# Experts of a transformer tower: a table per pick without adding, and the second product's weights kept in SBUF

### What does this kernel compute?

```python
# second layer (the first is alike: gelu gates, K = 3, E = 15)
t = _rmsnorm(x, norm_scale)
g = t @ gate_w.T + gate_b
vals, idx = jax.lax.top_k(gf, K)
w = jax.nn.softmax(vals, axis=-1)
combine = jnp.zeros((T, E), dtype=tf.dtype).at[jnp.arange(T)[:, None], idx].add(w)
h1 = jnp.einsum('th,efh->tef', tf, w1) + b1          # first product, 256 -> 2 * 256
h = _swiglu(h1)
hw = h * combine[:, :, None]
out = jnp.einsum('tef,ehf->th', hw, w2) + combine @ b2   # second product, 256 -> 256
return x + out.reshape(B, S, H)
```

### What does the change do?

Each token's picks now go to tables of their own (three or four, one per pick), each row of which is written once, with no adding, through a second list of indices, `tocols`; the two tables are no longer zeroed. Empty slots get an index out of bounds, and gather and scatter skip it. The waits between scatters go, and the result has eight buffers. The second product's weights of all experts (3.9 and 8.4 MB) are loaded during routing into `wd`, which stays in SBUF; TensorE reads the tile's expert number into a register ahead of each first product and takes the weights at an address computed from it. The tile's own load shrinks to 515 KB, and is requested one step earlier. The stages behind load and add one table per pick.

```diff
 routing_phase
+            sp.dma_start(wd[:], m.A["down"]).then_inc(wd_in, 16)
-            sp.wait_ge(zeroed, 1)
-            for q in range(2):
-                sp.dma_start(m.sums[q].rearrange("(p n) d -> p (n d)", p=P), zero[:]).then_inc(cleared, 16)
-            sp.dma_start(m.table[NT * TS:], zero[:, 0:D]).then_inc(cleared, 16)
...
-            own(V.scalar_tensor_tensor(idcols[:], pid[:, 0, 0:M], -1.0, lost[:], ALU.add, ALU.add))
+            V.tensor_scalar(lost[:], pid[:, 0, 0:M], 0.0, NOWHERE, ALU.is_equal, ALU.mult)
+            for k in range(1, K):
+                last = V.tensor_scalar(past[k - 1][:], pid[:, 0, 0:M], k * m.NTOK + 0.5, -float(m.NTOK), ALU.is_ge, ALU.mult)
+            own(last)
+            own(V.scalar_tensor_tensor(place[:], pid[:, 0, 0:M], -1.0, lost[:], ALU.add, ALU.add))
+            V.tensor_copy(tocols[:], place[:])
+            before = place
+            for k in range(1, K):
+                own(V.tensor_tensor(token[:] if k < K - 1 else idcols[:], before[:], past[k - 1][:], ALU.add))
+                before = token
 experts_phase
-    R = 4
+    R, RY = 4, 8
-    WC = KC * 2 * F + KC * D + 6
+    WC = KC * 2 * F + 6
-        y = [sb(f"y{r}", [ETILE, D]) for r in range(R)]
+        y = [sb(f"y{r}", [ETILE, D]) for r in range(RY)]
...
             def load(i, r):
-                free(sp, y_ps, t - 3)
+                free(sp, mid_ready, t - 3)
...
+            for r in range(R):
+                nc.gpsimd.memset(xg[r][:], 0.0).then_inc(x_set, 1)
+            pool.wait_ge(x_set, R)
             def gather(t):
                 free(pool, xt_ps, t - 3)
-                nc.gpsimd.indirect_dma_start(xg[t % R][:], None, m.table,
-                                             bass.IndirectOffsetOnAxis(idcols[:, t:t + 1], 0)).then_inc(x_in[t % R], 16)
+                nc.gpsimd.indirect_dma_start(xg[t % R][:], None, m.table, bass.IndirectOffsetOnAxis(idcols[:, t:t + 1], 0),
+                                             bounds_check=m.NTOK - 1, oob_is_err=False).then_inc(x_in[t % R], 16)
             def scatter(t):
                 pool.wait_ge(y_ready, t + 1)
-                if t >= 2:
-                    pool.wait_ge(y_out[(t - 2) % R], 16 * ((t - 2) // R + 1))
-                nc.gpsimd.indirect_dma_start(m.sums[t % 2], bass.IndirectOffsetOnAxis(idcols[:, t:t + 1], 0), y[t % R][:], None,
-                                             compute_op=ALU.add).then_inc(y_out[t % R], 16)
+                nc.gpsimd.indirect_dma_start(m.picked, bass.IndirectOffsetOnAxis(tocols[:, t:t + 1], 0), y[t % RY][:], None,
+                                             bounds_check=m.K * m.NTOK - 1, oob_is_err=False).then_inc(y_out[t % RY], 16)
...
+            def expert_of(i, r):
+                return pe.value_load(te[0:1, bass.ds(R * i + r, 1)], min_val=0, max_val=E - 1)
-                    last = nc.tensor.matmul(py[q][:, 0, 0:D], mid[q][:, f], down(r, f), start=f == 0, stop=f == KC - 1)
+                    last = nc.tensor.matmul(py[q][:, 0, 0:D], mid[q][:, f], wd[:, bass.ds(e, 1), f * D:(f + 1) * D].rearrange(
+                        "p o d -> p (o d)"), start=f == 0, stop=f == KC - 1)
...
+                    behind = (i, r - 1) if r > 0 else (i - 1, R - 1)
+                    e = None if first and r == 0 else expert_of(*behind)
                     up_products(i, r)
-                    if not (first and r == 0):
-                        down_products(*((i, r - 1) if r > 0 else (i - 1, R - 1)))
+                    if e is not None:
+                        down_products(*behind, e)
...
-                free(act, y_out[r], 16 * i)
-                A_(y[r][:], py[q][:, 0, 0:D], ACT.Copy, scale=wcols[:, t:t + 1]).then_inc(y_ready, 1)
+                free(act, y_out[t % RY], 16 * (t // RY))
+                A_(y[t % RY][:], py[q][:, 0, 0:D], ACT.Copy, scale=wcols[:, t:t + 1]).then_inc(y_ready, 1)
 Combine.add, and output_phase alike
-        own(self.nc.vector.tensor_tensor(rows, rows, self.yg[q][:, 0], ALU.add))
-        self.nc.vector.tensor_tensor(rows, rows, self.yg[q][:, 1], ALU.add).then_inc(self.added, 1)
+        for k in range(K - 1):
+            own(self.nc.vector.tensor_tensor(rows, rows, self.yg[q][:, k], ALU.add))
+        self.nc.vector.tensor_tensor(rows, rows, self.yg[q][:, K - 1], ALU.add).then_inc(self.added, 1)
```

More of the change, by code:

```diff
@@ L42 @@
 LIMIT = 7.0
+NOWHERE = 1048576.0
 LN2_HIGH = 0.693359375
@@ L713, in __init__ @@
         self.A = {k[3:]: v for k, v in A.items() if k.startswith(f"m{n}_")}
[L714 to L717, removed]
+        self.NTOK = self.NT * self.TS
+        self.table = nc.dram_tensor(f"moe{n}_rows", (self.NTOK, D), F32).ap()
+        self.rows = self.table.rearrange("(t p) d -> t p d", p=self.TS)
+        self.picked = nc.dram_tensor(f"moe{n}_picked", (picks * self.NTOK, D), F32).ap()
+        self.by_pick = self.picked.rearrange("(k n) d -> k n d", k=picks)
 def moe0_input_phase(nc, h, ident, m, lg):
@@ L991, in add, with routing_phase @@
             "p (t d) -> p t d", t=w), h[:, 2 * g:2 * g + w, :], ALU.add).then_inc(self.b_done, 1)
-def routing_phase(nc, h, ident, m, lg, comb, te, idcols, wcols):
+def routing_phase(nc, h, ident, m, lg, comb, te, idcols, tocols, wcols, wd):
     E, K, M, C, TS, NT = m.E, m.K, m.M, m.C, m.TS, m.NT
@@ L1011, in routing_phase @@
         hot_p, hot_t = sb("hot_p", [TS, NT, K, ETILE]), sb("hot_t", [TS, NT, K, 2, M])
-        ratio, spare, lost = sb("ratio", [TS, NT, K]), sb("spare", [ETILE, 1]), sb("lost", [ETILE, M])
-        zero = sb("zero", [P, m.NR * D // P])
-        count, tok = sb("count", [TS, ETILE]), sb("tok", [TS, NT])
+        ratio, lost, past = sb("ratio", [TS, NT, K]), sb("lost", [ETILE, M]), [sb(f"past{k}", [ETILE, M]) for k in range(K - 1)]
+        place, token = sb("place", [ETILE, M]), sb("token", [ETILE, M])
+        zero = sb("zero", [B, D])
+        count, tok = sb("count", [TS, ETILE]), sb("tok", [TS, NT, K])
         e5 = sb("e5", [TS, 5, E])
         ti = sb("ti", [TS, E], I32)
-        tef, cmp = sb("tef", [1, M]), sb("cmp", [1, M, E])
+        tef = sb("tef", [1, M])
+        cmp = hot_p[0:1].rearrange("p t k e -> p (t k e)")[:, 0:M * E].rearrange("p (m e) -> p m e", e=E)
         desc, real, padslot = sb("desc", [TS, E]), sb("real", [TS, NT]), sb("padslot", [TS, NT, K])
@@ L1027, in routing_phase @@
             "mask_ready", "rank_ps", "slots_ready", "ones_set", "hot_even", "hot_odd", "hot_w", "ids_ps"))
-        zeroed, cleared = sem("zeroed"), sem("cleared")
+        zeroed, cleared, wd_in = sem("zeroed"), sem("cleared"), sem("wd_in")
         block = ph.block()
@@ L1039, in _ @@
             for dst, name in ((desc, "desc"), (real, "real"), (padslot, "padslot"), (iot, "tile_no"), (tri, "tri"),
-                              (count, "count"), (tok, "tok"), (spare, "spare")):
+                              (count, "count"), (tok, "tok")):
                 sp.dma_start(dst[:], m.A[name]).then_inc(c_in, 16)
@@ L1043, in _ @@
                 add_b2.load(sp)
-            sp.wait_ge(zeroed, 1)
-            for q in range(2):
-                sp.dma_start(m.sums[q].rearrange("(p n) d -> p (n d)", p=P), zero[:]).then_inc(cleared, 16)
-            sp.dma_start(m.table[NT * TS:], zero[:, 0:D]).then_inc(cleared, 16)
-            sp.wait_ge(cleared, 16 * 3)
+            sp.dma_start(wd[:], m.A["down"]).then_inc(wd_in, 16)
+            if m.first:
+                sp.wait_ge(zeroed, 1)
+                for k in range(K):
+                    sp.dma_start(m.by_pick[k].rearrange("(b s) d -> b s d", b=B)[:, S], zero[:]).then_inc(cleared, 16)
+                sp.wait_ge(cleared, 16 * K)
+            sp.wait_ge(wd_in, 16)
         def hot_tile(eng, t, k):
-            return eng.tensor_scalar(hot_t[:, t, k, 0], count[:, 0:M], tile_f[:, t, k:k + 1], tok[:, t:t + 1],
+            return eng.tensor_scalar(hot_t[:, t, k, 0], count[:, 0:M], tile_f[:, t, k:k + 1], tok[:, t, k:k + 1],
                                      ALU.is_equal, ALU.mult)
@@ L1059, in _ @@
             G.memset(zero[:], 0.0).then_inc(zeroed, 1)
-            pool.wait_ge(c_in, 16 * 8)
+            pool.wait_ge(c_in, 16 * 7)
             pool.wait_ge(slots_ready, 1)
@@ L1070, in _ @@
             own = Own(dve, own_v)
-            dve.wait_ge(c_in, 16 * 8)
+            dve.wait_ge(c_in, 16 * 7)
             for k in range(K):
@@ L1107, in _ @@
             own(V.tensor_tensor(wts[:], ex[:], ssum[:, 1].unsqueeze(2).to_broadcast([TS, NT, K]), ALU.mult))
-            own(V.reciprocal(ratio[:], tok[:].unsqueeze(2).to_broadcast([TS, NT, K])))
+            own(V.reciprocal(ratio[:], tok[:]))
             own(V.tensor_tensor(ratio[:], ratio[:], wts[:], ALU.mult))
@@ L1120, in _ @@
             own(V.tensor_scalar(base, base, float(ETILE), None, ALU.mult))
-            own(V.tensor_tensor(cmp[:], end[0:1].unsqueeze(1).to_broadcast([1, M, E]),
+            own(V.tensor_tensor(cmp, end[0:1].unsqueeze(1).to_broadcast([1, M, E]),
```

(78 more changed lines are left out.)

### What did one profiled run look like?

The page is one execution under the profiler, slowest core; times in us unless marked ns, Lnnn a source line. Parts: engine busy times, 40 slices in busy tenths (PEclk is TensorE's granted clock), DMA queues, the critical chain, the costliest instruction groups (busy, mean ns, idle before and its releaser), DMA issues. The chain is left out here.

```text
span 2016.1 us, 37284 instructions
## 1 busy us (share of the span) xinstructions
PE 1409.8 (70%) x13394; PEld 1164.9 (58%) x13394; DVE 1054.2 (52%) x3354; ACT 628.4 (31%) x1582; POOL 691.5 (34%) x621
## 2 busy tenths in 40 slices
PE   0536986983888884661975446999843478888885
PEld 0536764763687773441865334777743468777773
DVE  8973344329133331641369953777446745555554
ACT  0001332112243332110577533666321333322221
POOL 6530000004266776300710020201110657766762
PEclk9995897995599997775988867999855789999996
DMA  1000001001199996333036584545003079999995
GB/s 46 1 1 22 1 1 43 21 28 82 34 289 301 291 287 159 98 102 98 25 119 274 250 297 144 180 139 174 1 15 134 0 234 308 306 282 278 295 283 145
DMA packets 144407, 291.80 MB, mean 145 GB/s; under 512 B 28088, under 2 KB 113796, under 8 KB 141716
## 3 DMA queue, kind: packets, MB, share of 16 engines
q1 hardware_dynamic: 104852, 243.75, 34.8%
q0 software_dynamic: 39424, 46.31, 11.2%
HBM read 209.85 MB, written 80.05 MB: 144 GB/s over the span
## 5 line engine op out<-in xcount | busy, mean ns | idle before, releaser
L1273 POOL DMA_INDIRECT moe_sum<-ex_y,moe_idcols x160 | 255.1, 1594 | 127.7 <-ACT ex_y L1353 84.5
L1759 PE MATMUL bi_ps<-bi_pos,bi_spread 64*32 64x128 f32 x4128 | 140.4, 291 | 90.8 <-ACT bi_spread L1769 48.3
L1302 PE MATMUL ex_pg<-ex_xT,ex_w 128*128 128x128 f32 x1280 | 179.7, 284 | 26.3 <-DMA ex_w<-in_m_w 20.2
L1265 POOL DMA_INDIRECT ex_xg<-moe_rows,moe_idcols x160 | 159.0, 994 | 103.9 <-issue 72.1
L1759 PEld LDWEIGHTS bi_ps<-bi_pos,bi_spread 64*32 64x32 f32 x4128 | 120.6, 116 | 110.8 <-ACT bi_spread L1769 58.5
L1302 PEld LDWEIGHTS ex_pg<-ex_xT,ex_w 128*128 128x128 f32 x1280 | 157.0, 193 | 45.5 <-issue 27.4
L1353 ACT ACTIVATE ex_y<-ex_py,moe_wcols 128x256 f32<-128x256 f32 x160 | 75.8, 474 | 321.4 <-DMA moe_sum<-ex_y,moe_idcols 278.7
L1302 PE MATMUL ex_pl<-ex_xT,ex_w 128*128 128x128 f32 x1280 | 171.2, 277 | 0.0
L1311 PE MATMUL ex_py<-ex_w,ex_mid 128*128 128x256 f32 x640 | 165.4, 381 | 1.0 <-DVE ex_mid L1400 0.6
L1302 PEld LDWEIGHTS ex_pl<-ex_xT,ex_w 128*128 128x128 f32 x1280 | 158.0, 194 | 0.0
L2188 ACT ACTIVATE a_pr<-a_sc,a_nm 128x257 f32<-128x257 f32 x256 | 115.6, 500 | 102.2 <-DVE a_nm L2144 102.1
(11 more groups left out here) (354 smaller groups left out, 2828.8 us busy)
## 6 DMA issues: line engine op xcount, KB each, us to landing
ex_w<-in_m_w SPq DMA_DIRECT2D x160, 771.0 KB, 6.2
a_bt<-attn_bias SPq DMA_DIRECT2D x64, 516.0 KB, 6.0
attn_bias<-bi_T SPq DMA_DIRECT2D x14, 2322.0 KB, 7.9
moe_sum<-rt_zero SPq DMA_DIRECT2D x4, 2304.0 KB, 9.5
pj_yg<-moe_sum POOLq DMA_DIRECT2D x16, 258.0 KB, 10.2
out_yg<-moe_sum SPq DMA_DIRECT2D x16, 256.0 KB, 3.9
ex_xg<-moe_rows,moe_idcols POOLq DMA_INDIRECT x160, 5.5
moe_sum<-ex_y,moe_idcols POOLq DMA_INDIRECT x160, 6.2
```

The source lines that it names most:

```text
L1265: nc.gpsimd.indirect_dma_start(xg[t % R][:], None, m.table, bass.IndirectOffsetOnAxis(idcols[:, t:t + 1], 0)).then_inc(x_in[t % R], 16)
L1273: nc.gpsimd.indirect_dma_start(m.sums[t % 2], bass.IndirectOffsetOnAxis(idcols[:, t:t + 1], 0), y[t % R][:], None, compute_op=ALU.add).the ...
L1302: last = nc.tensor.matmul(banks[q][:, 0, f * P:(f + 1) * P], up(r, c, f0 + f), xT[q][:, c], start=c == 0, stop=c == KC - 1)
L1759: last = nc.tensor.matmul(ps[s % 4][g * MB:(g + 1) * MB, i // 3, (i % 3) * NBK:(i % 3 + 1) * NBK], spread[s % 2][rw, c, i], pos[rw, table, ...
```

### How fast was the old version?

| | before |
|---|---|
| time, median of 3 | 2012.73 us (2009.72 to 2020.94) |
| profiled execution, span | 2016.1 us |
| TensorE matmul / VectorE / ScalarE / GpSimd busy | 70% / 52% / 31% / 34% |
| granted TensorE clock, mean | 0.853 |
| queue q1 (plain loads and stores) | 243.75 MB in 34.8% of 16 engines' span |
| queue q0 (issued by GpSimd: gathers, scatters) | 46.31 MB in 11.2% of 16 engines' span |
| experts stage of the first layer | 548 to 787 us |
| experts stage of the second layer | 1620 to 1985 us |

### Faster or slower?

The kernel now needs 4.4% less time.

| | before | after |
|---|---|---|
| time, median | 2013.74 us | 1924.72 us |
| ratio, with its 95% interval | | 0.9555 [0.9532, 0.9578] |
| profiled execution, span | 2016.1 us | 1922.7 us |
| first experts stage | 249.2 us | 202.9 us |
| projection behind it | 148.2 us | 160.6 us |

The stages are cut at the first load that SyncE issues in each. Both experts stages together became 116.2 us shorter, the two stages behind them 24.0 us longer, and the rest of the 93.4 us between the two spans is 1.2 us.

A forecast was written before the change was run, and what follows sets the result against it. DMA and TensorE were taken to share the experts stages' bound, with TensorE binding afterwards. Saving 32 us in tiles and some 5 in drains, less 12 and about 5 added behind, gave 20 us: 1992 us, between 1948 and 2040.

The forecast's parts named there:

- the sum: Whole kernel: 37 us saved in the experts stages less 17 us added behind them, 20 us in all.
- TensorE's own pace: Experts stages: TensorE binds after the change, at 3.1 us per tile plus what the register read costs.
- The register read in TensorE's queue: Experts stages: of 0.8 us, as on SyncE, the transposes (0.43 us) cover half; a tile takes 3.4 us.
- What held the tile at 3.62 us: Experts stages before: DMA queues, busy 97 to 98%, and TensorE share the bound; ScalarE's scatter wait holds up its queue.
- ScalarE's wait of 2.4 us for scatters: Experts stages before: ScalarE stands still 2.4 us per tile until an earlier adding scatter lands, holding up its queue.
- The DMA term: Experts stages: without 256 of 771 KB of weights and the adding, a tile's DMA falls from 3.5 to at most 2.8 us.
- The costs behind the stages: Output stage: two more adds of 0.70 us in nine groups, 12 us; projection: one more add and load per image, about 5 us.
- The loading of all the second weights during routing: Routing: the 12 MB of weights loaded there should be hidden.
- The strongest way to the other side: Experts stages: the read stops TensorE's queue 0.8 us, tiles take 3.9 us, time about 2075 us; chance of slower 0.22.

### Why was the prediction wrong?

The forecast was 1992 us, faster by 1%; the kernel took 1924.72 us, faster by 4.5%. What shortened it: a tile of the experts stages fell from 3.62 to 2.87 us, TensorE's own pace, and both stages together became 116.2 us shorter, against 24.0 us more in the stages behind them. The direction was right, and TensorE did become the limit, as forecast. Two terms of the sum were mis-sized, both of the time per tile that would be left; and of what had held the tile before, the forecast saw only a part.

- **TensorE's own pace.** The forecast took it as TensorE's busy time over the tiles before the change, 3.1 us. After the change a tile takes 2.87 us with TensorE busy without a break. Where its work comes in pieces, busy time holds more per tile: one matmul's record is 0.28 us long, while eight in a row take 1.06 us, and a break leaves the last one's tail uncovered. The right figure stood in the trace of before: at the start of its first experts stage, ahead of the waits for scatters, two tiles' transposes are 2.87 us apart.
- **The register read in TensorE's queue.** For the address of its weights TensorE now reads the tile's expert number into a register. The forecast took 3.4 us per tile, so 0.2 to 0.3 us for this read, from SyncE, which took 0.83 us from the end of a product to its load with such a read between. On TensorE it costs nothing that can be seen: the first product starts 0.22 us after the transposes with the read between them, as it did before the change without one, and a tile takes 2.87 us either way. The trace shows why: one such read with its register arithmetic ran from 1702.3 to 1703.2 us in the sequencer's queue while matmuls were going on, and was done a microsecond before the first product that it can stand before. The Trainium skill, "Advanced Engine Details and Errata", section "Engine Queue Depths", gives TensorE a queue of 64 entries; the unbroken matmuls agree with a read that runs ahead of the array, though no run here shows a depth.

Together these made 3.4 us of what is 2.87, and a saving of 0.2 us per tile of what was 0.75 (3.62 to 2.87), over 160 tiles 120 us. The two experts stages became 116.2 us shorter; the forecast had given them 37.

Further steps of the forecast, and what the runs showed:

- **What held the tile at 3.62 us.** The forecast named the DMA queues and ScalarE's wait for scatters, and left out GpSimd, which issues the scatters and gathers. Before the change TensorE's matmuls waited 25.4 of 280 us for gathered rows and 5.2 us for weights. The steps from before to after, one at a time, in the second stage: with only the second product's weights moved into SBUF a tile took 3.38 us; with the tables also made one per pick but still added to, without waits between scatters, with more result buffers and with empty slots skipped, 3.24 us; with the adding gone too, 2.87 us. The last and largest step was GpSimd's: an adding scatter occupied it for 1.59 us and a writing one for 1.02 us, and with a gather of 1.04 us and gaps of 0.3 us before each, the adding pair took 3.24 us of every tile. Two runs show that it was GpSimd: with the gathers left out, and fixed rows loaded by SyncE in their place, the tile fell to 2.91 us although every scatter still added; and with scatters that write, an additional memset of 0.54 us on GpSimd, which puts nothing on the DMA queues, raised the tile from 2.87 to 3.03 us.
- **Both parts were needed.** With a table per pick written without adding, but all 771 KB of weights still loaded per tile, a tile took 3.21 us and TensorE waited for weights (whether for their bytes, or because they were also requested one step later, was not told apart); that kernel took 1978.49 us, 33 us less than the kernel before beside it (2011.46 us). With only the weights moved into SBUF a tile took 3.38 us, and the kernel 1969.18 us, 42 us less. So with either part alone a tile stayed well above 2.87 us. In the experts stages the first gave 64 us and the second 45, against 116 for both, so the parts nearly add up; the first pays for the additional adds behind the stages (26.5 us in its run), the second pays nothing there.
- **The waits between scatters** cost nothing where the scatters only write: put back into the changed kernel, with the smaller ring of result buffers, they left it at 1924.96 us. With scatters that add, the step that took them away, together with the skipping of empty slots, was worth 0.14 us per tile (3.38 to 3.24); these were not told apart. ScalarE's wait of 2.4 us for scatters, which the forecast read as a cause, may thus be mostly where a backlog of GpSimd and of the queues showed; no run took these waits alone out of the kernel before.
- **The DMA term** held as the upper bound that it was: at most 2.8 us per tile was forecast, and the queues were busy for 0.81 of 2.87, 2.32 us. With the adding put back into the changed kernel it is 0.89 of 3.24, 2.88 us, so the adding cost the queues 0.56 us per tile.
- **The costs behind the stages.** The output stage grew by 11.6 us, against 12 forecast from two adds of 0.70 us in each of nine groups. The projection grew by 12.4 us, against 5: eight adds of 0.95 us are 7.6, and the first image's add came 16.5 us after the first load was issued in place of 12.3. GpSimd issues three loads per image in place of two, at 1.83 us each, which is less than half of these 4.2 us. No run took this stage apart, and it took 155 to 163 us in the other kernels with a third table. The loading of all the second weights during routing was hidden, as forecast: the two routings took 101.7 and 91.0 us, before the change 100.9 and 91.3.

The strongest way to the other side, a read that stops TensorE for 0.8 us per tile, did not come about: TensorE shows no break in the windows inside the experts stages.

### What carries over to other kernels?

Take an engine's pace from a stretch where nothing interrupts it, such as the first tiles of a loop, and not from its busy time over the loop. Where an engine waits for DMAs that GpSimd issues, add up what GpSimd spends per tile on issuing, the gaps included, and set it beside the pace of the others: here the queues' time was 3.55 of the 3.62 us per tile before and GpSimd's 3.19, both above TensorE's 2.87, and only both parts of the change together brought the tile to that pace. A scatter that adds is dearer than one that writes in two places, on the issuing engine and in the queues, so that a table per pick and one more add behind can pay.

### What did the runs show of the hardware?

- An indirect scatter with an add occupied GpSimd for 1.59 us per 128 rows of 1 KB, one without for 1.02 us, and about 0.3 us passed before each issue. The Trainium skill, "DMA: Bandwidth & Descriptors", section "SWDGE vs HWDGE vs iDMA", says that a DMA that accumulates can only be issued from GpSimd, so that the cost could not have been moved to another engine; no run here tried that.
- The same scatter took more queue time with the add: in the second experts stage the queues were busy for 2.88 us per tile against 2.32 us.
- Reading a register from SBUF and using it in a matmul's address did not slow TensorE's stream: 2.87 us per tile with it and without it. The read itself took 0.31 us at the median, in the sequencer's queue, beside running matmuls.
- One transfer of 3840 KB of weights, issued while routing ran, landed after 12.0 us.
